# Writing the q and k stacks to every third partition instead of to blocks of 32

### What does this kernel compute?

```
x = x + attention(layernorm(x))        # x: (4, 1024, 128), fp32, 16 heads of 8
x = x + ffn(layernorm(x))

q, k, v = heads(x @ c_attn_w.T + c_attn_b)
q_lat, k_lat, v_lat = q @ q2l_w.T + q2l_b, k @ kv2l_w.T + kv2l_b, v @ kv2l_w.T + kv2l_b   # 32 latents
q_lat, k_lat = rope(q_lat), rope(k_lat)
q_for_k = q_lat @ wqk_w.T + wqk_b
att = softmax(causal(q_for_k @ k_lat.T * 32 ** -0.5))
y = (att @ v_lat) @ l2o_w.T + l2o_b ;  y @ cproj_w.T + cproj_b
ffn: three layers with weights of +1 and -1, relu between them
```

### What does the change do?

The destination of each stack transfer is `part_no:96:3`, partitions part_no, part_no + 3, and so on, where it was 32 consecutive partitions from 32 * quadrant. The three parts so stand interleaved. q and k change alike, so each partition still pairs the same two values; sources, sizes, the order of the transfers, their semaphores and the matmuls stay.

```
-                    for quadrant, part in ((0, k_hi), (2, k_hi), (1, k_lo)):
-                        if quadrant == 1:
+                    for part_no, part in ((0, k_hi), (2, k_hi), (1, k_lo)):
+                        if part_no == 1:
                             sp.wait_ge(klo_kept[g][chunk], 1)
-                        sp.dma_start(ks[g][quadrant * L:(quadrant + 1) * L, :, cols], part[g % 2][:, cols]).then_inc(k_stacked[g][chunk], DMA)
+                        sp.dma_start(ks[g][part_no:PARTS:3, :, cols], part[g % 2][:, cols]).then_inc(k_stacked[g][chunk], DMA)
...
-                    for quadrant, part in ((0, q_hi), (1, q_hi), (2, q_lo)):
+                    for part_no, part in ((0, q_hi), (1, q_hi), (2, q_lo)):
...
-                        sp.dma_start(qs[g][quadrant * L:(quadrant + 1) * L, :, cols], part[g % 2][:, cols]).then_inc(q_stacked[g][n], DMA)
+                        sp.dma_start(qs[g][part_no:PARTS:3, :, cols], part[g % 2][:, cols]).then_inc(q_stacked[g][n], DMA)
...
-                        for quadrant in range(2):
-                            act.dma_start(qs[0][quadrant * L:(quadrant + 1) * L, :, cols], q_hi[0][:, cols]).then_inc(q_stacked[0][n], DMA)
+                        for part_no in range(2):
+                            act.dma_start(qs[0][part_no:PARTS:3, :, cols], q_hi[0][:, cols]).then_inc(q_stacked[0][n], DMA)
```

More of the change, by code:

```diff
@@ L520, in _ @@
                         sp.wait_ge(qhi_kept, W_NO[(g, n)] + 1)
-                    for quadrant, part in ((0, q_hi), (1, q_hi), (2, q_lo)):
-                        if quadrant < 2 and g == 0:
+                    for part_no, part in ((0, q_hi), (1, q_hi), (2, q_lo)):
+                        if part_no < 2 and g == 0:
                             continue
-                        if quadrant == 2:
+                        if part_no == 2:
                             sp.wait_ge(qlo_kept, W_NO[(g, n)] + 1)
-                        sp.dma_start(qs[g][quadrant * L:(quadrant + 1) * L, :, cols], part[g % 2][:, cols]).then_inc(q_stacked[g][n], DMA)
+                        sp.dma_start(qs[g][part_no:PARTS:3, :, cols], part[g % 2][:, cols]).then_inc(q_stacked[g][n], DMA)
                 elif step[0] == "G":
```

### Where does the old version spend its time?

The page is one execution under the profiler, slowest core; times in us unless marked ns, Lnnn a source line. Parts: engine busy times, 40 slices in busy tenths (PEclk is TensorE's granted clock), DMA queues, the critical chain, the costliest instruction groups (busy, mean ns, idle before and its releaser), DMA issues.

```text
span 126.1 us, 3087 instructions; the slowest of 8 cores (124.8 to 126.1 us)
## 1 busy us (share of the span) xinstructions
PE 114.3 (91%) x1163; PEld 70.0 (55%) x1163; DVE 91.6 (73%) x210; ACT 67.5 (54%) x146; POOL 46.8 (37%) x56
## 2 busy tenths in 40 slices
PE   6999985678988998999999999999999999789990
PEld 2366542241255873565565556656654676589890
DVE  0787795589999669996898769979966553466631
ACT  3030329203453389857886647844695989512330
POOL 2440056100999669999620000099900002020000
PEclk9999999655799999999999999999999999999999
DMA  3798039679878935950498000000000000000101
GB/s 89 180 299 265 10 101 164 134 138 189 211 246 181 159 50 148 157 72 6 115 149 115 1 0 5 0 6 5 0 1 6 0 3 5 5 0 0 42 0 42
DMA packets 8848, 10.41 MB, mean 83 GB/s; under 512 B 1121, under 2 KB 7265, under 8 KB 8833
## 3 DMA queue, kind: packets, MB, share of 16 engines
q1 hardware_dynamic: 7778, 9.53, 36.1%
q10 hardware_dynamic: 1056, 0.69, 2.0%
HBM read 4.04 MB, written 0.26 MB: 34 GB/s over the span
## 4 chain that ended last, share of the span: by engine, by line
PE 64%; DVE 12%; DMA 7%; ACT 6%; SPq 3%; issue 3%; ACTq 1%; DVEq 0%
PE bank L810 11%; PE bank L790 11%; DVE partial L1170 8%; PE bank L742 6%; PE bank L889 6%; PE bank L623 5%; DMA ks_all<-klat_lo 4%; DMA qs_all<-qlat_lo 3%; SPq L515 3%; PE bank L755 3%; PE bank L915 3%; PE bank L752 2%; ACT probs L1002 2%; PE bank L787 2%; PE bank L704 2%
## 5 line engine op out<-in xcount | busy, mean ns | idle before, releaser
L1170 DVE TENSOR_REDUCE partial<-bank 128x1 f32<-128x512 f32 (+2 forms) x72 | 45.1, 685 | 5.3 <-PE bank L742 3.1
L1002 ACT ACTIVATE probs<-bank 128x512 f32<-128x512 f32 (+2 forms) x80 | 39.8, 560 | 14.3 <-PE bank L790 14.0
L790 PE MATMUL bank<-qs_all,ks_all 97*128 97x256 f16 (+3 forms) x192 | 26.6, 246 | 0.3
L742 PE MATMUL bank<-ks_all,qs_all 96*128 96x256 f16 (+1 forms) x64 | 19.8, 362 | 3.5 <-DMA qs_all<-qlat_lo 2.4
L810 PE MATMUL bank<-probs,vg 128*9 128x256 f32 (+3 forms) x384 | 18.8, 327 | 0.0
L790 PEld LDWEIGHTS bank<-qs_all,ks_all 97*128 97x128 f16 x192 | 14.8, 97 | 7.0 <-ACT probs L1002 1.6
L551 POOL TENSOR_TENSOR rstd<-rstd,power 128x2 f32<-128x2 f32 x6 | 4.2, 704 | 26.0 <-DVE rstd L1057 25.9
L577 POOL TENSOR_TENSOR rope<-rope 128x512 f32<-128x512 f32 x9 | 11.4, 1267 | 2.8 <-DVE rope L1112 2.2
L810 PEld LDWEIGHTS bank<-probs,vg 128*9 128x9 f32 x384 | 8.0, 90 | 7.5 <-issue 2.3
L742 PEld LDWEIGHTS bank<-ks_all,qs_all 96*128 96x128 f16 x64 | 5.9, 99 | 10.1 <-issue 4.7
L588 POOL TENSOR_SCALAR probs<-probs 128x256 f32<-128x256 f32 x4 | 3.4, 846 | 18.0 <-ACT probs L1002 18.0
(11 more groups left out here) (125 smaller groups left out, 172.6 us busy)
## 6 DMA issues: line engine op xcount, KB each, us to landing
ks_all<-klat_hi SPq DMA_DIRECT2D x16, 128.0 KB, 4.0
in_parts<-qk_parts SPq DMA_DIRECT2D x6, 192.0 KB, 4.1
cos_sin<-in_cos_sin SPq DMA_DIRECT2D x2, 512.0 KB, 7.5
ks_all<-klat_lo SPq DMA_DIRECT2D x8, 128.0 KB, 4.3
qs_all<-qlat_hi SPq DMA_DIRECT2D x6, 128.0 KB, 3.3
pack_out<-in_out_w SPq DMA_DIRECT2D x1, 642.5 KB, 7.8
pack_bits<-in_bits SPq DMA_DIRECT2D x1, 448.0 KB, 7.9
x_keys<-in_x_keys SPq DMA_DIRECT2D x3, 128.0 KB, 3.7
```

The costliest lines, as they stand in the source:

```text
L742: last = nc.tensor.matmul(job[:, h * w:(h + 1) * w], qs[g][0:PARTS, h0 + h, i * P:(i + 1) * P], ks[g][0:PARTS, h0 + h, k0:k0 + w], start=T ...
L790: last = nc.tensor.matmul(to[:, h, :], ks[g][0:SHIFT_ROW + 1, e * heads + h, j * P:(j + 1) * P], qs[g][0:SHIFT_ROW + 1, e * heads + h, q0: ...
L1002: nc.scalar.activation(probs[unit % RING][:, e * heads:(e + 1) * heads, 0:n], bank[S_BANKS[m % len(S_BANKS)]][:, 0:heads * n].rearrange("p ...
L1170: nc.vector.tensor_reduce(partial[:, g, h0:h0 + heads, half, slot:slot + 1].rearrange("p h o -> p (h o)"), job[:, 0:heads * w].rearrange(" ...
```

### How long did it take before?

| what | value |
|---|---|
| time, median of 2 runs | 129.17 us (128.14 to 130.19) |
| the profiled execution's own time | 127.92 us |
| its span, slowest of 8 cores | 126.1 us (124.8 to 126.1) |
| busy: PE, DVE, ACT, POOL | 91%, 73%, 54%, 37% |
| chain that ended last, by engine | PE 64%, DVE 12%, DMA 7%, ACT 6%, SyncE's issues 3% |
| of it, DMA ks_all<-klat_lo and DMA qs_all<-qlat_lo | 4% and 3% |
| granted TensorE clock, mean of the core | 0.957 |

### What happened to the run time?

Run time went down by 0.54%.

The kernel takes 127.59 us (median of 28 runs), the kernel before 128.14 us (27 runs): the ratio is 0.9946, with a 95% interval of 0.9927 to 0.9965. That is 0.69 us less (0.0054 x 128.14), 0.45 to 0.94 by the interval; the medians themselves are 0.55 us apart.

The account below looks back on a forecast made before the run. Bound early by TensorE's wait for the first q part, later by TensorE itself. An early 0.8 to 1.3 us, perhaps some clock, and 0.2 later make about 1.3 us off 128.1 to 130.2: 127.5 us, range 125.6 to 129.2.

Parts of the forecast that it names:

- The bound: Early, TensorE waits 2.4 us for the first q part; while the last group's stacks are written, TensorE itself is busy throughout.
- The rate: Stack writes, 156 GB/s in 61 to 68.5 us, rise by about a third to some 210 GB/s, where issues limit.
- The gain at the first matmul: Wait for the first q part: of 1.8 us queueing, a third more rate returns 0.8 to 1.3 us.
- Passed on: The early 0.8 to 1.3 us reaches the end, since VectorE waits for those matmuls, busy only 1.16 of 2 us.
- The clock: At 0.53 after TensorE's early idle time; a shorter gap may return a few tenths of a us more.
- The later groups: While the last group's stacks are written, TensorE waited only 0.2 us for a k part; gain about 0.2 us.
- The sum: Whole kernel: early and later gains together about 1.3 us, giving 127.5 us.
- strongest case for slower: Strided issues of 1.2 us for 0.6 make the last group's nine transfers over 5 us longer; about 132 us; slower 0.05.

### Why was the prediction right in direction and range, and where it was wrong?

A stack here is what a score matmul contracts over: three copies of 32 partitions, each written by one DMA. The gather is six further copies, 192 KB each, of q and k for groups 1 to 3 from `qk_parts` to `in_parts`, which the change does not touch.

**The bound: right.** The prediction took it that a fuller DMA rate would act at one place only, the wait for the first q part, since TensorE is busy all the time while the later stacks are written. Before the change TensorE waited 2.0 to 2.7 us there, on every core, and 0.2 to 0.3 us for a k part on seven of eight cores. After it the first wait is 0.9 to 1.6 us and the second is gone.

**The rate: right, and the main cause of the gain.** Writing each part to every third partition halves what a packet costs the DMA engines: in 61 to 68.5 us a share of 0.97 at 156 GB/s became 0.47 at 159 GB/s, and 128 KB transfers land in 2.3 us for 4.0 to 4.3. In the densest stretch, 64 to 66 us, 200 GB/s move for 149, near the 210 GB/s at which by the prediction's estimate the issues become the limit. The Trainium skill, SBUF — State Buffer, section "Door 1: The DMA port swizzle", has partitions 0 to 31 on 8 of the 16 ports and, by its map, every third of 0 to 95 on all 16; the trace agrees with it. With the first two parts on every second partition of 0 to 63, which by that map are 8 ports again, 128 KB transfers took 3.7 to 3.8 us; that agrees for the most part. The queue's packets took 36.1% of the engines' time before, 26.0% with every third partition and 32.5% there, and this third of the relief is not explained by the map. The same page, section "The DMA setup-cost knee", has about 2 us of fixed cost in every transfer; the trace agrees for the stacks, where the quickest transfer after the change took 2.0 us and the k parts, at 2.3, are near that; the output's stores of 64 KB, at 1.6 us, took less, so here that cost is not the same in every transfer.

**The gain at the first matmul: right in size, 0.8 to 1.1 us for a forecast of 0.8 to 1.3.** On the mean of the cores the first score matmul starts 3.27 us after the first q_lo issue for 4.37, which is 1.1 us. With only the first group's stacks on every third partition, the same as the changed kernel up to there, it starts at 3.71 us; with only the later groups' there, the same as the kernel before, at 4.23; with these two traces the mean gain is 0.8 us.

**"Passed on": the step that failed.** The prediction let this gain run on to the end, because VectorE waits for those matmuls. It did not ask what the next matmuls wait for. At the second batch of score matmuls 0.43 us are left in the one pair of traces and 0.20 on the mean of two pairs, at the row maxima 0.65 and 0.37. Two transfers take the rest:

- The second q part. It goes to every third partition too, but its last transfer, a copy of q_hi, is issued 4.1 us after the first q_lo part in either kernel, just ahead of the gather, and lands hardly sooner: 7.43 us after that issue for 7.71, mean of the cores, and 8.2 us for 8.1 in the traces with the change in the first group alone and in the later groups alone. With the change the second batch starts 0.20 us after this landing on all eight cores; before, it did so on six. On core 5 ScalarE issued the last of it at 23.3 us, and the slowest of these four transfers took 3.8 us, which makes 27.1 us; its line in the trace (durations of the issue in ns, then first and last start in us):

```profile
L986 ACTq DMA_DIRECT2D qs_all<-qlat_hi x4: 554/602/650, 15.2 to 23.3; - x4
...
DMA to landing us min/median/max: 2.0/2.1/3.8
```

The batch began at 27.24 us, by the timeline of TensorE:

```profile
27.24 0.61 PE L742 MATMUL bank<-ks_all,qs_all 96*128 96x512 f16 x2 [2.67 <-DVE partial L1170]
```

The profile names VectorE as the releaser, but that reduction had ended at 26.25 us (23.17 + 3.08), a microsecond before. With half of the gather replaced by zeros the first matmul came 1.02 us earlier still, and the second batch moved by 0.17 us. That this transfer holds the batch is read from these times; no run took it away by itself, and why it takes 3.0 to 3.8 us, where the one issued 0.6 us ahead of it takes 2.2, is open.

- The gather, whose first copy is issued 4.7 us after the first q_lo part in either kernel. Before the change no core waited for it; now the first latent matmul of group 1 starts 0.14 us after its landing on all eight cores, and the profile puts waits of 0.4 to 0.9 us down to it on six. The copy it waits for even lands 0.2 us later than before (10.12 us after the first q_lo issue for 9.91), for SyncE issues it 0.9 us later: on core 5 the issue of the copy ahead of it took 2.00 us. Why that issue is stretched is open. With half of it replaced by zeros the changed kernel takes 126.74 us (0.9848 of the time before), the kernel before with the same edit 127.99 us (0.9976): the distance between them grows from 0.54% to 1.28%. Part of that growth, the earlier first q part, is not the gather's; the 0.7 us between second batch and first latent matmul (2.62 to 1.90 us) are.

From that latent matmul on the gain is passed on whole: to the row maxima it is 11.27 us before, 11.25 after, and 11.25 to 11.28 with either part of the change alone or with half of the gather replaced by zeros.

**The clock: more time at the high level, and no time given back that can be seen.** The prediction hoped for a few tenths from a shorter time at the low level. In 23 to 25 us the granted clock is 1.00 (2.4 GHz) on four of eight cores after the change, where one had it before, and the first four score matmuls take 0.60 us on every core, where four of eight took 0.86 to 1.01. The mean granted clock of the whole kernel is 0.971 (23 executions) for 0.966 (26); over some 125 us, with the low level at half the high one, that is by estimate 1.2 us less at the low level. But TensorE then idles 2.2 to 2.7 us in front of the second batch, so what the early matmuls save is lost there, and in 29 to 31 us the clock is 0.50 (1.2 GHz) on every core, as before. Nor did a shorter low stretch after it help: the 11.3 us from the first latent matmul to the row maxima stayed the same in the changed kernel with half of the gather replaced by zeros, where TensorE had the low level for 3.8 us of 26 to 36 us, in place of 6.9.

**The later groups: 0.2 us forecast, and seen in the waits.** The spans gain 0.40 us after the last k issue. But the kernel before with half of the gather replaced by zeros, which still had waits of 0.1 to 0.3 us for a k part, was 0.31 us faster in that stretch than the kernel before, so only the waits themselves, some 0.2 us, are safe to count; with the change in the first group alone they were 0.15 us or less. With the change in the first group alone the ratio was 0.9987, in the later groups alone 0.9984, both with intervals that hold 1 and not the 0.9946 of the whole: neither part gives all of the gain, and how it is split between them stays open.

**The sum.** 1.3 us were forecast, from an early 0.8 to 1.3 and the rest; 0.69 us were measured (128.14 to 127.59 us as medians, ratio 0.9946). That the forecast time of 127.5 us is so near to 127.59 is in part luck: 127.5 and 1.3 us of gain make 128.8 us for the kernel before, which takes 128.14, and this error and the gain that was half as large cancel. The main cause of this outcome: each stack part, spread over three times the partition range, lands sooner, which starts the first scores 0.8 to 1.1 us earlier, and the second q part and the gather, which land no more than 0.3 us sooner, take back about 0.45 us of that. What is left, 0.35 to 0.65 us, and the 0.2 us of the k parts make 0.55 to 0.85 us, and 0.69 (0.45 to 0.94) were measured. The prediction's strongest case for slower, that strided destinations make issues dearer, did not come true: on the slowest core the median issue of a stack part took 587 ns in both kernels.

### What carries over to other kernels?

Where a DMA writes to few partitions and the DMA share is near 1 at a low rate, look at which partitions it writes, not only at how many bytes: an interleaved layout cost nothing here and halved the time of the packets. Then put down, for the wait that gets shorter, what the engine waits for next and when that transfer is issued; a gain ends where the next transfer's own chain begins. An experiment that leaves out a transfer should leave the matmuls' shapes alone.

### What did the runs show that was not expected?

- Matmuls of 512 columns over 64 and over 96 partitions in turn start 0.54 us apart at the granted clock of 0.50, over 128 and 96 partitions 0.43 us. The Trainium skill, TensorEngine Tiling (Array Packing), section "Key Properties", has a drain of TensorE at every change of the tiling mode, and its section "Available Configurations" counts 64 rows as a mode of its own; by that rule, the 0.11 us are this drain; the spacing agrees, but no run here tests it. With half of the gather left out in this way the kernel took 2.6% longer, not less.
- Every second of 64 partitions gave a third of the relief in DMA time (32.5% for 36.1%; every third of 96 gave 26.0%), and still a ratio of 0.9955 (0.9927 to 0.9982), not told apart from the 0.9946 of the whole change.
- The first q_lo part landed in 2.7 to 3.4 us after the change, and in 2.0 to 2.1 us with half of the gather replaced by zeros, though that edit acts on transfers issued later and on VectorE in the first 5 us. What does this is open.
